# Expert stage in two phases: sums carried in the gathered rows for nine batches, scatter-adds for seven

## The edit

The rows of `xn_rows` become twice as wide (704 values): the second half holds 256 sums. SyncE clears the sums: 14 half batches in the first stage, 18 after it. The expert stage runs in two phases, each over all eight experts. In the first (9 batches, 72 units) a gather brings a row with its sums, VectorE adds the unit's result to them, and a plain scatter writes the second half back; a gather waits until the scatter of the same batch's previous unit has landed, and runs four units ahead. In the second (7 batches, 56 units) a gather brings the first half only, eight units ahead, and the scatter adds into `out` as before. During that phase SyncE loads the sums and the old output of each of 18 half batches (512 KB each) into two buffers, VectorE adds them in 36 pieces, and SyncE stores the result. The loops over units are unrolled on TensorE, ScalarE and VectorE.

```diff
+FIRST = 9
+FIRST_UNITS = FIRST * E
+ROW = 2 * GROW
+SLOTS = 14
+AHEAD = 4
+AHEAD_LATER = 8
+SUM_STEP = FIRST_UNITS + 2
+SUM_SPAN = EXPERT_UNITS - 3 - SUM_STEP
...
-        xn_rows = nc.dram_tensor("xn_rows", [NTOK, GROW], F32, kind="Internal").ap()
+        xn_rows = nc.dram_tensor("xn_rows", [NTOK, ROW], F32, kind="Internal").ap()
...
+        xn_pairs = xn_rows.rearrange("n (s d) -> (n s) d", s=2)
...
         @block.sync
+            def clear(h):
+                sp.dma_start(xn_halves[h][:, :, GROW:ROW], zero_row[:, :].unsqueeze(1).to_broadcast([P, TPH, GROW])
+                             ).then_inc(zeros_in, 16)
+
             def step(k, m, s):
+                if m % 4 == 1 and has(s, 8, UNITS):
+                    if s == 9 or s is None:
+                        sp.wait_ge(zero_set, 1)
+                    clear(2 * FIRST + 2 * (k - 1) + m // 4)
...
             sp.dma_start(w_fo, Wfo.rearrange("e j d -> j e d")).then_inc(wfo_in, 16)
+            for h in range(2 * FIRST):
+                clear(h)
...
+            def load_sums(c):
+                landed, count = unit_scattered(FIRST_UNITS - FIRST + c // 2)
+                sp.wait_ge(landed, count)
+                wait(sp, sums_out[c % 2], 16 * (c // 2))
+                sp.dma_start(sum_rows[:, c % 2].rearrange("p (t d) -> p t d", d=D), xn_halves[c][:, :, GROW:GROW + D]
+                             ).then_inc(sums_in[c % 2], 16)
+                sp.dma_start(sum_old[:, c % 2].rearrange("p (t d) -> p t d", d=D), out_halves[c]
+                             ).then_inc(sums_in[c % 2], 16)
+
+            load_sums(0)
+            load_sums(1)
+            for c in range(2 * FIRST):
+                sp.wait_ge(sum_step, 2 * c + 2)
+                sp.dma_start(out_halves[c], sum_old[:, c % 2].rearrange("p (t d) -> p t d", d=D)
+                             ).then_inc(sums_out[c % 2], 16)
+                if c + 2 < 2 * FIRST:
+                    load_sums(c + 2)
...
         @block.vector
-                    wait(dve, scattered[(m - 3) % 8], 16 * (2 * k + (m - 3) // 8))
...
-                    nc.vector.tensor_scalar(xp[:, (m - 3) % 8, :], ps[6 + u % 2][:, 0:D], row_scale[:, u % 2:u % 2 + 1], None,
-                                            ALU.mult).then_inc(xp_done, 1)
+                    if n - 3 < FIRST_UNITS:
+                        row_sums = unit_slot(n - 3)[:, GROW:GROW + D]
+                        nc.vector.scalar_tensor_tensor(out=row_sums, in0=ps[6 + u % 2][:, 0:D],
+                                                       scalar=row_scale[:, u % 2:u % 2 + 1], in1=row_sums,
+                                                       op0=ALU.mult, op1=ALU.add).then_inc(xp_done, 1)
+                    else:
+                        nc.vector.tensor_scalar(unit_slot(n - 3)[:, 0:D], ps[6 + u % 2][:, 0:D],
+                                                row_scale[:, u % 2:u % 2 + 1], None, ALU.mult).then_inc(xp_done, 1)
+                piece = sum_piece(n)
+                if piece is not None:
+                    c, part = piece // 2, slice(piece % 2 * HALF, (piece % 2 + 1) * HALF)
+                    dve.wait_ge(sums_in[c % 2], 32 * (c // 2 + 1))
+                    nc.vector.tensor_tensor(sum_old[:, c % 2, part], sum_rows[:, c % 2, part], sum_old[:, c % 2, part],
+                                            ALU.add).then_inc(sum_step, 1)
...
         @block.gpsimd
+            pool.wait_ge(zeros_in, 32 * NB)
...
-            for n in range(-10, EXPERT_UNITS + 3):
-                ahead, behind = n + 10, n - 3
-                if ahead < EXPERT_UNITS:
-                    wait(pool, rope_done, ahead - 15)
-                    nc.gpsimd.indirect_dma_start(
-                        out=xg[:, ahead % 16, :], out_offset=None, in_=xn_rows,
-                        in_offset=bass.IndirectOffsetOnAxis(ap=row_ids[:, ahead:ahead + 1].bitcast(U32), axis=0)
-                    ).then_inc(gathered[ahead % 16], 16)
...
+            def gather(u):
+                if u >= FIRST_UNITS:
+                    j = u - FIRST_UNITS
+                    landed, count = unit_scattered(FIRST_UNITS - SLOTS + j // 2 if j < 2 * SLOTS else u - 2 * SLOTS)
+                    pool.wait_ge(landed, count)
+                elif u >= FIRST:
+                    landed, count = unit_scattered(u - FIRST)
+                    pool.wait_ge(landed, count)
+                table, rows = (row_ids, xn_rows) if u < FIRST_UNITS else (pair_ids, xn_pairs)
+                nc.gpsimd.indirect_dma_start(
+                    out=unit_slot(u), out_offset=None, in_=rows,
+                    in_offset=bass.IndirectOffsetOnAxis(ap=table[:, u:u + 1].bitcast(U32), axis=0)
+                ).then_inc(unit_gathered(u)[0], 16)
+
+            for n in range(-AHEAD, EXPERT_UNITS + 3):
...
+                if n + AHEAD < FIRST_UNITS:
+                    gather(n + AHEAD)
+                if FIRST_UNITS <= n + AHEAD_LATER < EXPERT_UNITS:
+                    gather(n + AHEAD_LATER)
+                behind = n - 3
                 if behind >= 0:
                     pool.wait_ge(xp_done, behind + 1)
...
+                    if behind < FIRST_UNITS:
+                        nc.gpsimd.indirect_dma_start(
+                            out=xn_pairs, out_offset=bass.IndirectOffsetOnAxis(
+                                ap=pair_ids[:, behind:behind + 1].bitcast(U32), axis=0),
+                            in_=unit_slot(behind)[:, GROW:ROW], in_offset=None).then_inc(scattered[behind % 8], 16)
+                    else:
+                        if behind >= FIRST_UNITS + NB - FIRST:
+                            landed, count = unit_scattered(behind - (NB - FIRST))
+                            pool.wait_ge(landed, count)
+                        nc.gpsimd.indirect_dma_start(
+                            out=out_rows, out_offset=bass.IndirectOffsetOnAxis(
+                                ap=row_ids[:, behind:behind + 1].bitcast(U32), axis=0),
+                            in_=unit_slot(behind)[:, 0:D], in_offset=None, compute_op=ALU.add
+                        ).then_inc(scattered[behind % 8], 16)
```

More of the change, by code:

```diff
@@ L122, in build @@
         frac = sb("frac", [P, 2, 2, HALF])
[L123 removed]
+        wide = sb("wide", [P, SLOTS * ROW])
         trig = wide[:, 0:8 * HALF].rearrange("p (s c n t) -> p s c n t", s=2, c=2, n=2)
@@ L149, in build @@
         row_base = sb("row_base", [P, EXPERT_UNITS], I32)
+        zero_row = sb("zero_row", [P, GROW])
         row_ids = sb("row_ids", [P, EXPERT_UNITS], I32)
+        pair_ids = sb("pair_ids", [P, EXPERT_UNITS], I32)
         w_fo = x_flat[:, 0:E * D].rearrange("p (e d) -> p e d", e=E)
         tanh_flat = tanhs[:, :, :, :].rearrange("p s n t -> p (s n t)")
-        xg = wide[:, 0:16 * GROW].rearrange("p (s w) -> p s w", s=16)
-        xp = retr[:, :, :, :].rearrange("p h c t -> p (h c t)").rearrange("p (s w) -> p s w", s=8)
+        sum_rows, sum_old = [a.rearrange(n, t=HALF).rearrange("p (s w) -> p s w", s=2) for a, n in (
+            (retr[:, :, :, :].rearrange("p h c t -> p (h c t)").rearrange("p (n t) -> p n t", t=HALF), "p n t -> p (n t)"),
+            (frac[:, :, :, :].rearrange("p s n t -> p (s n t)").rearrange("p (n t) -> p n t", t=HALF), "p n t -> p (n t)"))]
         xg_split = w_split[:, 0, :, :, :].rearrange("p c h d -> p (c h d)").rearrange(
@@ L215, in build @@
             "wr_col_done")]
-        gathered = [sem(f"gathered{i}") for i in range(16)]
+        gathered = [sem(f"gathered{i}") for i in range(SLOTS)]
+        gathered_later = [sem(f"gathered_later{i}") for i in range(SLOTS)]
+        sums_in, sums_out = [[sem(f"{n}{i}") for i in range(2)] for n in ("sums_in", "sums_out")]
+        sum_step, pair_ids_done, zero_set, zeros_in = [sem(n) for n in ("sum_step", "pair_ids_done", "zero_set", "zeros_in")]
         scattered = [sem(f"scattered{i}") for i in range(8)]
@@ L251, in has, with unit_phase, unit_slot, unit_gathered @@
             return s is None or lo <= s < hi
[L253 to L271, removed]
+        def unit_phase(n):
+            if n < FIRST_UNITS:
+                return n // FIRST, n % FIRST
+            return E + (n - FIRST_UNITS) // (NB - FIRST), (n - FIRST_UNITS) % (NB - FIRST)
+        def unit_slot(n):
+            if n < FIRST_UNITS:
+                return wide[:, n % SLOTS * ROW:(n % SLOTS + 1) * ROW]
+            j = n - FIRST_UNITS
+            place = (FIRST_UNITS + j // 2) % SLOTS * 2 + j % 2
+            return wide[:, place * GROW:(place + 1) * GROW]
+        def unit_gathered(n):
+            if n < FIRST_UNITS:
+                return gathered[n % SLOTS], 16 * (n // SLOTS + 1)
+            j = n - FIRST_UNITS
+            return gathered_later[j % SLOTS], 16 * (j // SLOTS + 1)
+        def unit_scattered(n):
+            return scattered[n % 8], 16 * (n // 8 + 1)
+        def sum_piece(n):
+            p = [p for p in range(4 * FIRST) if SUM_STEP + p * SUM_SPAN // (4 * FIRST) == n]
+            return p[0] if p else None
```

(132 more changed lines are left out.)

43 lines of the change are left out of this document (20 added, 23 removed).

## What the kernel has to compute

```
xn = layernorm(x)
logits = sigmoid(xn @ Wr.T)                               # 16 x 1024 x 8
topk_vals, topk_I = top_k(logits.transpose(0, 2, 1), 128) # per batch and expert
Xg = take(xn, topk_I)                                     # 128 rows of 256, per batch and expert
Q, K, V = split(Xg @ Wqkv[e])                             # 256 -> 3 x 128
Q, K = rope(Q, topk_I), rope(K, topk_I)                   # first 64 columns
A = softmax(where(causal by topk_I, Q @ K.T / sqrt(128)))
Xpre = ((A @ V) * topk_vals) @ Wo[e]                      # 128 -> 256
ffn[b, topk_I] += Xpre                                    # one token may be taken by several experts
out = x + attn(xn) + ffn
```

## Where the time went without the edit

| | value |
|---|---|
| median of 3 runs | 1013.4 us |
| profiled execution, its time / its span | 1012.1 us / 1010.4 us |
| first gather issued, after the top-k stretch | 592.0 us |
| busy share of the span: PE, DVE, POOL, ACT | 85%, 86%, 78%, 69% |
| DMA share and GB/s, 640 to 760 us | 0.59, 99 |
| DMA share and GB/s, 760 to 880 us | 0.58, 97 |
| busy in 760 to 880 us: PE, DVE, ACT, POOL | 105.0, 91.3, 67.4, 97.0 us |
| queue of GpSimd's DMAs | 73.42 MB, 43.2% of 16 engines' span |
| queue of SyncE's DMAs | 62.94 MB, 19.5% of 16 engines' span |

### Its profile

How to read it: one execution, slowest core, us unless ns; L and a number is a source line. 1 busy time by engine, 2 the same in 40 slices (tenths; PEclk the granted TensorE clock), 3 DMA queues, 4 the chain that set the end, 5 groups by cost and what they waited for, 6 DMA issues and landing times.

```text
span 1010.4 us, 17682 instructions
## 1 busy us (share of the span) xinstructions
PE 862.2 (85%) x4708; PEld 704.7 (70%) x4708; DVE 873.0 (86%) x2334; ACT 697.9 (69%) x1595; POOL 783.4 (78%) x748
## 2 busy tenths in 40 slices
PE   8899999999999999999962039999888888888881
PEld 7577777777777777777752039999777777777770
DVE  5899999999999999999989958998777777777771
ACT  6999999999999999999840016666555555555550
POOL 3588989999999999898871047888888888888885
PEclk9999999999999999999985559999999999999996
DMA  9668777787777788765552325555555555555654
GB/s 329 194 167 207 181 184 154 182 205 187 189 160 168 200 198 189 176 138 99 95 127 42 125 72 99 98 101 98 95 98 98 99 99 96 98 97 97 99 91 52
DMA packets 80747, 138.41 MB, mean 137 GB/s; under 512 B 23849, under 2 KB 61250, under 8 KB 80450
## 3 DMA queue, kind: packets, MB, share of 16 engines
q0 software_dynamic: 35840, 73.42, 43.2%
q1 hardware_dynamic: 43234, 62.94, 19.5%
q10 hardware_dynamic: 1632, 1.57, 0.5%
HBM read 69.75 MB, written 91.23 MB: 159 GB/s over the span
## 4 chain that ended last, share of the span: by engine, by line
POOL 22%; PE 13%; DVE 8%; issue 6%; ACT 2%; DMA 1%; SPq 0%; DVEq 0%; ACTq 0%; POOLq 0%
POOL out_x L1100 14%; POOL wide L1094 8%; PE kq_banks L500 5%; DVE x_sb L715 2%; DVE top L713 2%; DVE found L911 2%; PE proj_banks L516 2%; PE bank L528 1%; PE bank L533 1%; PE kq_banks L523 1%; PE bank L506 1%; PE kq_banks L379 1%; DMA wide<-xn_rows,row_ids 1%; PE bank L398 1%; PE proj_banks L415 1%
## 5 line engine op out<-in xcount | busy, mean ns | idle before, releaser
L1100 POOL DMA_INDIRECT out_x<-retr,row_ids x128 | 203.9, 1593 | 40.8 <-issue 36.9
L379 PE MATMUL kq_banks<-xn_split,w_split 128*128 128x512 f32 x768 | 194.5, 402 | 1.3 <-DVE frac L756 1.3
L1094 POOL DMA_INDIRECT wide<-xn_rows,row_ids x128 | 126.0, 984 | 80.2 <-DVE row_ids L919 41.5
L500 PE MATMUL kq_banks<-xn_split,w_split 128*128 (+1 forms) x768 | 169.1, 356 | 0.2 <-ACT sq_area L662 0.2
L379 PEld LDWEIGHTS kq_banks<-xn_split,w_split 128*128 128x128 f32 x768 | 139.6, 188 | 30.7 <-issue 2.1
L827 DVE TENSOR_TENSOR_SCAN w_nat<-bank,wide 128x1024 f32<-128x1024 bf16 x64 | 146.0, 2282 | 0.0
L415 PE MATMUL proj_banks<-wo_c,retr 128*128 128x257 f32 x496 | 135.8, 400 | 9.2 <-DVE row_area L744 9.2
L500 PEld LDWEIGHTS kq_banks<-xn_split,w_split 128*128 128x128 f32 x768 | 130.5, 192 | 0.8 <-ACT sq_area L662 0.6
L398 PE MATMUL bank<-xn_split,w_split 128*128 128x512 f32 x384 | 106.0, 411 | 19.4 <-DVE wide L799 18.7
L668 ACT ACTIVATE w_split<-kq_banks 128x256 fp32r<-128x256 f32 x128 | 49.0, 383 | 93.5 <-PE kq_banks L523 93.5
L398 PEld LDWEIGHTS bank<-xn_split,w_split 128*128 128x128 f32 x384 | 67.2, 188 | 63.4 <-DVE wide L799 51.8
(11 more groups left out here) (139 smaller groups left out, 2190.7 us busy)
## 6 DMA issues: line engine op xcount, KB each, us to landing
out_x<-row_area POOLq DMA_DIRECT2D x64, 512.0 KB, 5.7
x_sb<-in_L_attn_x SPq DMA_DIRECT2D x32, 512.0 KB, 4.4
xn_rows<-row_area SPq DMA_DIRECT2D x32, 512.0 KB, 3.3
xn_rows<-rope_rows SPq DMA_DIRECT2D x16, 384.0 KB, 9.1
row_area<-in_L_ffn_Wqkv SPq DMA_DIRECT2D x8, 384.0 KB, 6.0
wide<-xn_rows,row_ids POOLq DMA_INDIRECT x128, 3.0
out_x<-retr,row_ids POOLq DMA_INDIRECT x128
logit_rows<-lg_sb SPq DMA_DIRECT2D x64, 16.0 KB
```

The lines of the kernel that those rows point to most:

```text
L379: mm = pe.matmul(bank[:, :], w_split[:, n, c, wp, f * P:(f + 1) * P], part[:, j, c, :], start=(g + c == 0), stop=(g + c == 3))
L500: mm = pe.matmul(ps[1][:, 0:QW], xg_split[:, m % 2, xpart, c * P:(c + 1) * P], w_cur[:, row + c, wp, :], start=(g + c == 0), stop=(g + c = ...
L1094: nc.gpsimd.indirect_dma_start(out=xg[:, ahead % 16, :], out_offset=None, in_=xn_rows, in_offset=bass.IndirectOffsetOnAxis(ap=row_ids[:, a ...
L1100: nc.gpsimd.indirect_dma_start(out=out_rows, out_offset=bass.IndirectOffsetOnAxis(ap=row_ids[:, behind:behind + 1].bitcast(U32), axis=0), ...
```

## A guess before measuring

GpSimd's 3.17 us a unit was to yield to TensorE (2.65 us allowed) for 72 units, then DMA (3.5 us). Terms -37 + 8 + 21 = -8 us gave 1005 us, range 985 to 1027.

## Timing with the edit

The kernel now needs 1.0% less time.

The changed kernel takes 1002.57 us (median of 4 runs, 997.91 to 1007.32) against 1012.58 us for the kernel before (4 runs on the same chip): a ratio of 0.990, 95% interval 0.9863 to 0.9938. Its times scatter over 9 us, those of the kernel before over 3 us; the profiled execution is the slowest of the four, so its phases come out a few microseconds long.

What follows compares the result with a forecast made beforehand.

Steps and rivals of the forecast that it cites:

- the gather's 0.97 us: First 72 units: GpSimd's time for a plain scatter, estimated from the gather, giving about 2.55 us a unit for GpSimd.
- 28 MB beside adding scatters: Last 56 units: SyncE's transfers take about 86 us of all sixteen DMA engines, 1.7 us for each of 51 units.
- First term off: First 72 units: TensorE's 2.61 us takes over, 2.65 us allowed for waits and longer rows; 37 us saved.
- the forecast's 8 us: Expert stage: some 8 us lost because fewer gathers are prefetched before the first scatter.
- Second term off: Last 56 units: DMA sets the pace, 1.84 plus 1.7 us making 3.5 us, above 3.17 us; 19 us given back.
- 21 us forecast: Last 56 units: loss of 19 us from the DMA pace plus 2 us for 36 more adds on VectorE.
- 29 us of gain: First 72 units: 37 us saved by the faster unit, less some 8 us for fewer prefetched gathers.
- The clears: First stage and top-k stretch: 23 MB fall where DMA is partly free or idle; nothing counted.
- The slower end: Later units: transfers queue, two sum buffers turn round too slowly, 3.9 us a unit, 1026 us; chance of slower 0.35.

## Looking back

### Why the prediction was right, and where two terms were off

The kernel gained 10.0 us (1012.58 to 1002.57 us, ratio 0.990, interval 0.9863 to 0.9938); 8 us were forecast.

**The main cause of the gain** is GpSimd's cheaper scatter. In the kernel before, an adding scatter and a gather occupied GpSimd for 3.17 us a unit, while TensorE needs 2.61 us. A plain scatter takes GpSimd 1.04 us instead of 1.6 us. With nothing altered in the kernel before but its scatters made plain, it ran at 2.66 us a unit and took 957.38 us instead of 1012.08 us. The change does this for 72 of 128 units, and that part of the stage fell from 230.4 to 206.9 us. The forecast took the gather's 0.97 us as the price of a plain scatter, which was close.

**What gives most of it back** is the traffic that adds the sums to the output. Without the loads, adds and stores the changed kernel took 987.62 us, so they cost 15.0 us. With only the adding cut to one column of 512 it still took 999.31 us: transfers are most of the cost, what VectorE's adds cost beyond them is 0 to some 5 us and not settled. The DMA engines are 0.96 busy, loads of the old output take 6.4 us, and VectorE stops up to 4 us for them. The forecast had this much right: 28 MB beside adding scatters fill the engines and VectorE waits for sums. That the engines would then set the pace was not so (the second term below).

**First term off: 2.65 us for a unit of the first phase.** It measured 2.87 us in the slowest run's profile, 2.83 and 2.84 us in two runs of the changed kernel that altered only its second phase. The forecast saw the waits, that gathers follow a landed scatter and bring rows twice as long, and allowed only 0.04 us above TensorE's 2.61 us for them. When the scatters went to a tensor nobody reads, so that no gather waited for one, the unit was still 2.81 us. With a lead of eight units in addition it was 2.70 us and the kernel 5.8 us faster. Those 0.11 us a unit, 7.7 us over the 72 units, have two sources. In the first 60 units it is 4.3 us (2.70 instead of 2.77 us a unit): a gather four units ahead that takes 3.8 us to land leaves little room when anything is late. In the last twelve it is 3.4 us: with a lead of four GpSimd issues four more gathers there, 76 instead of 72 beside the 72 scatters, to reach the lead of eight of the second phase. Such gathers were in the forecast's 8 us. The wait for the scatter is about 0.03 us a unit by single profiles. The last 0.05 us, 2.70 instead of 2.65 us, belong to TensorE and VectorE: with the lead of eight the chain that ended last holds no GpSimd and no DMA from 612 to 800 us; TensorE's unit repeats every 2.62 us, and at each of the two splits of the next expert's weights among nine units VectorE adds 0.32 us to the chain, which makes 2.69 us. The change doubled these splits from 16 to 32, because each phase goes through all experts, and the forecast had no term for it. The lead is short because of that wait: with nine batches in turn, a gather issued eight units ahead would wait for a scatter that has not been issued. What makes a gather with a lead of four late in the first place isn't settled; two stumbles of the changed kernel's chain pass through VectorE's split of the weights as well (0.6 us each).

**Second term off: 3.5 us for a unit of the second phase, set by the DMA engines.** It was the sum of 1.84 us of DMA time that a unit held before and 1.7 us for its share of the 28 MB. The second figure was right: 0.515 x 130 us over 39 units is 1.72 us. The first was taken as fixed and was not: beside the other traffic, GpSimd's transfers held the engines for 0.440 x 130 / 39 = 1.47 us a unit. And full engines did not set the pace. While gathers ran, a unit took 3.36 us, against 3.21 us without the sums; 27 of 44 units took 3.17 to 3.25 us, GpSimd's own time for a gather and an adding scatter, and the chain that ended last from 830 to 962 us holds only GpSimd's instructions and the gaps between them. From the second phase's first scatter to its last, 55 intervals, the sums add 15.8 us (161.7 to 177.5 us). While gathers run it is 6.4 us, which comes in single units of up to 4.6 us, the longest of them around VectorE's longest stops for the sums. The other 9.3 us come after the last gather: without the sums GpSimd issues the last scatters every 1.87 us, with them it waits nine times for VectorE's results and needs 2.72 us (2.41 us in the run whose adds have one column). TensorE's clock adds to a stop: after it had been idle for 1.91 us to 968.27 us, it was granted 0.50 of full speed from 970 to 972 us, the lower of its two levels (1.2 instead of 2.4 GHz), and two matmuls that otherwise take 0.60 us took 1.06 us. The mean granted clock from 830 to 960 us is 0.97 with the sums and 1.00 without.

Against the kernel before, whose last 55 intervals took 158.0 us, the loss of 19.6 us was near the 21 us forecast, but not by the forecast's way. 15.8 us are the sums'. The other 3.7 us (161.7 against 158.0 us) are there without them: two more gathers fall among these intervals, because the lead is eight and no longer ten, an estimated 2.5 us of it at GpSimd's 1.27 us each. The forecast had booked all that a shorter lead costs, as 8 us, against the first phase.

By parts, 29 us of gain were forecast for the first 72 units and 23.5 us measured, 21 us of loss for the others and 19.6 us measured. The total came within 3 us partly by luck: in the second part a pace forecast too slow stood beside a tail and two gathers that were not forecast there.

**The clears** of 23 MB cost nothing that can be seen, as forecast. 18 of them fill the engines from 520 to 575 us at up to 400 GB/s, while VectorE searches the top tokens until after 590 us; the first gather started at 592.65 us instead of 592.0 us. A stretch of the kernel after shows it (busy us of PE, PEld, DVE, ACT, POOL; PE clock, DMA share, GB/s):

```profile
540.00:560.00 20.00, 1.68 (x6) 1.31 (x4) 19.48 (x28) 0.17 (x1) 2.04 (x4) 0.50 1.07 342
```

**The slower end** that was named, buffers that turn round too slowly and 3.9 us a unit, did not come: VectorE's waits for sums came to 11.7 us from 830 to 970 us.

The Trainium skill, "DMA: Bandwidth & Descriptors", section "Issuing engines are not separate DMA queues", says that transfers started by different engines run on the same 16 DMA engines and interleave. The trace agrees: SyncE's queue and GpSimd's hold 51.5% and 44.0% of them from 830 to 960 us, and gathers land in 5.0 us there instead of 3.0 us.

### What to carry to other kernels

Price an indirect scatter by its issue on GpSimd: where GpSimd sets the pace, an addition moved out of the DMA into an engine with room is worth the difference until the next engine sets the pace (here 0.54 of 0.57 us a unit, from 3.20 to 2.66 us), but the bytes that then carry the sums must fit beside what the DMA engines already do. Where a gather must wait for an earlier scatter to land, the distance between the two caps how far gathers can run ahead; reckon the landing time against that lead before taking the faster pace of the engines. A lead that has to grow again later costs its gathers there. To add up the DMA shares of two streams gives a warning, not the new pace: here the pace stayed GpSimd's, and the cost came in single stops and in the tail, where GpSimd would otherwise have run ahead.

### What the runs showed that was not expected

- The adding itself is dear twice over. With the same 128 rows of 1024 bytes, a scatter took GpSimd 1.59 us with it and 1.02 us without, and a unit's transfers held the sixteen DMA engines for 1.85 us with it and 1.01 us without.
- The DMA time that a unit's gather and adding scatter are booked with is not a constant of the work: 1.85 us alone, 1.47 us beside SyncE's transfers. That part of it is waiting which others can fill fits this, but no run here shows what the engines do in that time.
- Doubling a gathered row from 1408 to 2816 bytes took landing from 3.0 to 3.8 us and left GpSimd's time for the gather at 0.99 us.
